# Gated sums of a graph layer in fp32: whole messages and nodes in place of three bf16 pieces, packed register words

**Trace summary.** How to read it: one execution, slowest core, us unless ns; L and a number is a source line. 1 busy time by engine, 2 the same in 40 slices (tenths; PEclk the granted TensorE clock), 3 DMA queues, 4 the chain that set the end, 5 groups by cost and what they waited for, 6 DMA issues and landing times. The chain is left out here.

```text
span 7098.5 us, 95387 instructions
## 1 busy us (share of the span) xinstructions
PE 4295.2 (61%) x21707; PEld 3657.6 (52%) x21713; DVE 3081.5 (43%) x8742; ACT 760.5 (11%) x1705; POOL 4260.5 (60%) x4362
## 2 busy tenths in 40 slices
PE   3465666455555677777767777766666654333333
PEld 1343444344444577777646676655555554333333
DVE  5565666555555455555425555552222212222222
ACT  2222222000000111111110000001111000000000
POOL 0577777777777577777507777753222100777776
PEclk9766666555555555555555555555555555555555
DMA  6111111321111211111211111124444321111112
GB/s 167 35 38 38 38 38 39 46 44 39 39 39 39 31 38 38 38 38 37 32 40 20 20 20 20 20 21 133 129 131 123 107 71 55 39 39 39 39 39 37
DMA packets 490705, 360.86 MB, mean 51 GB/s; under 512 B 378243, under 2 KB 421118, under 8 KB 490421
## 3 DMA queue, kind: packets, MB, share of 16 engines
q0 software_dynamic: 132672, 166.85, 12.3%
q1 hardware_dynamic: 354545, 192.05, 10.5%
q10 hardware_dynamic: 3460, 1.63, 0.1%
HBM read 273.28 MB, written 86.95 MB: 51 GB/s over the span
## 5 line engine op out<-in xcount | busy, mean ns | idle before, releaser
L922 POOL DMA_INDIRECT sum_rows<-table,sum_stage x2496 | 2417.9, 969 | 1222.8 <-issue 688.1
L1048 PE MATMUL sum_acc<-sum_scaled,sum_onehot 128*128 128x48 f32 (+1 forms) x3328 | 806.4, 417 | 910.6 <-DVE sum_scaled L966 910.6
L1048 PEld LDWEIGHTS sum_acc<-sum_scaled,sum_onehot 128*128 128x128 f32 x3328 | 741.4, 328 | 1004.0 <-issue 1004.0
L1048 PE MATMUL sum_acc<-sum_rows,sum_onehot 128*128 128x49 f32 x3328 | 806.3, 417 | 685.5 <-DMA sum_rows<-table,sum_stage 685.4
L1048 PEld LDWEIGHTS sum_acc<-sum_rows,sum_onehot 128*128 128x128 f32 x3328 | 741.3, 328 | 821.7 <-issue 821.7
L922 POOL DMA_INDIRECT sum_rows<-table_r,sum_stage x832 | 790.5, 950 | 467.4 <-issue 252.8
L808 POOL DMA_INDIRECT sorted<-edge,at x816 | 796.0, 975 | 279.3 <-issue 255.1
L937 DVE TENSOR_SCALAR sum_onehot<-iota,edge 128x128 f32<-128x128 f32 x3328 | 769.0, 309 | 144.5 <-DVE edge_top L960 59.9
L1243 PE MATMUL gated_acc<-gated_window,gated_onehot 128*128 x1440 | 430.9, 300 | 313.2 <-issue 313.2
L890 ACT CAST sum_stage<-edge 128x4 int32 (+1 forms) x832 | 162.6, 197 | 3535.9 <-PE sum_acc L1048 3435.3
L1019 PE MATMUL sum_side<-max_rows,ident 128*128 x1664 | 424.8, 437 | 0.0
(11 more groups left out here) (340 smaller groups left out, 5443.3 us busy)
## 6 DMA issues: line engine op xcount, KB each, us to landing
gated_window<-parts SPq DMA_DIRECT2D x90, 588.0 KB
sum_rows<-table,sum_stage POOLq DMA_INDIRECT x2496
parts<-gated_parts SPq DMA_DIRECT2D x52, 588.0 KB
gated_lanes<-lane_rows SPq DMA_DIRECT2D x52, 512.0 KB
sorted<-sentinel SPq DMA_DIRECT2D x32, 728.0 KB, 13.3
gated_gate<-sorted SPq DMA_DIRECT2D x52, 384.0 KB, 5.6
attr<-in_edge_attr_dram SPq DMA_DIRECT2D x100, 160.0 KB
sum_rows<-table_r,sum_stage POOLq DMA_INDIRECT x832
```

The source lines that it names most:

```text
L922: pool.indirect_dma_start(rows[h][:, u, :], None, table, bass.IndirectOffsetOnAxis(ap=stage[h][:, u:u + 1], axis=0)).then_inc(s_rows[h], 16)
L1048: last = pe.matmul(acc[:, bass.ds(tiles[u], 1), 0:used], onehot[h][:, u, :], scaled[h][:, u, 0:used], start=False, stop=False, skip_group_ ...
```

**Starting point.**

- time, median of 3: 7093.44 us (7092.03 to 7094.95)
- profiled execution: 7100.33 us, span 7098.5 us
- busy in the span: PE 4295.2 us, PEld 3657.6, DVE 3081.5, POOL 4260.5, ACT 760.5
- granted TensorE clock, mean: 0.538
- stretch 4715 to 4770 us (end of the third edge pass, then the join): PE busy 28.49 us, clock 0.50
- stretch 4900 to 5550 us (spreads and gathers): PE busy 444.21 us, PEld 374.53, DVE 154.87, POOL 185.43, clock 0.50
- stretch 5620 to 5900 us (gathers alone): PE busy 165.35 us, PEld 149.07, DVE 41.19, clock 0.50

**Reference program.**

```python
gate = silu(edge_attr @ W1.T + b1) @ W2.T + b2
gate = gate + adapt_logit                       # one number per edge
cw = where(distances < CUTOFF, 0.5 * (cos(pi * distances / CUTOFF) + 1), 0)
mj = node_mult[dst]
msg = gate * h[dst] * (cw * mj)[:, None]
agg = segment_sum(msg, src, num_segments=N)
tot = segment_sum(mj, src, num_segments=N)
x = h + agg / clip(tot, 1e-08, None)[:, None]
# then a layer norm
```

**Modification.** Nodes, one-hot masks and messages of the gated phase become fp32, so a slot is spread by one matmul in place of three, and a pair is summed by one in place of two. The conversions into pieces on ScalarE, VectorE and GpSimd go, and messages are stored whole (196 bytes in place of 294). The source of a register also changes: in place of one word for each tile, place and turn, a word holds the tiles of four slots, or place and turn of two pairs; TensorE's queue divides and takes remainders to have them apart.

```diff
-        turned = ring("turned", [P, B, P], BF16)
+        turned = ring("turned", [P, B, P])
-        rem = ring("rem", [P, B, MSG])
-        parts = ring("parts", [P, B, 3, MSG], BF16)
-        window = ring("window", [P, B, 3, MSG], BF16)
-        onehot = ring("onehot", [P, P, B], BF16)
+        window = ring("window", [P, B, MSG])
+        onehot = ring("onehot", [P, B, P])
...
                 def store(g, h):
-                    sp.wait_ge(s_low, g + 1 + 2)
-                    sp.dma_start(pieces[:, bass.ds(g * B, B), :], parts[h][:, :, :, :].rearrange("p b n f -> p b (n f)")).then_inc(s_put[h], 16)
+                    sp.wait_ge(s_mixed, g * 2 + 4)
+                    sp.dma_start(pieces[:, bass.ds(g * B, B), :], msg[h][:, :, :]).then_inc(s_put[h], 16)
...
                 def spread(g, h):
-                    pe.reg_load(s.tile_regs, s.chunk_tile_i[0:1, bass.ds(g * B, B)])
-                    tiles = [pe.snap(r, min_val=0, max_val=TILES - 1) for r in s.tile_regs]
+                    words = s.word_regs[0:B // PACK]
+                    pe.reg_load(words, s.tile_word[0:1, bass.ds(g * (B // PACK), B // PACK)])
+                    words = [pe.snap(r, min_val=0, max_val=QT ** PACK - 1) for r in words]
...
-                            for k in range(3):
-                                last = pe.matmul(h_ps[n][:, u, 0:F], turned[h][:, n * 8 + u, :], s.h3[:, bass.ds(tiles[n * 8 + u], 1), k, :],
-                                                 start=k == 0, stop=k == 2)
+                            j, k = divmod(n * 8 + u, PACK)
+                            last = pe.matmul(h_ps[n][:, u, 0:F], turned[h][:, n * 8 + u, :], s.h[:, bass.ds(((words[j] // QT ** k) % QT).with_bounds(min_val=0, max_val=TILES - 1), 1), :],
+                                             start=True, stop=True)
...
                 def gather(n, h, turn):
-                    pe.reg_load(s.tile_regs, s.item_acc[0:1, bass.ds(n * B, B)])
-                    at = [pe.snap(r, min_val=0, max_val=5 * ACC - 2 * MSG) for r in s.tile_regs]
-                    pe.reg_load(s.turn_regs, s.item_turn[0:1, bass.ds(n * B, B)])
-                    turns = [pe.snap(r, min_val=0, max_val=B - 1) for r in s.turn_regs]
+                    pe.reg_load(s.word_regs, s.item_word[0:1, bass.ds(n * (B // 2), B // 2)])
+                    words = [pe.snap(r, min_val=0, max_val=(QT * B) ** 2 - 1) for r in s.word_regs]
...
                     for u in range(B):
-                        of = window[h][:, bass.ds(turns[u], 1), :, :].rearrange("p b n f -> p (b n f)")
-                        pe.matmul(flat[:, bass.ds(at[u], 2 * MSG)], onehot[h][:, :, u], of[:, 0:2 * MSG], start=False, stop=False, skip_group_check=True)
-                        last = pe.matmul(flat[:, bass.ds(at[u] + MSG, MSG)], onehot[h][:, :, u], of[:, 2 * MSG:], start=False, stop=False, skip_group_check=True)
+                        word = words[u // 2] // 512 if u % 2 else words[u // 2]
+                        last = pe.matmul(acc[:, bass.ds(word % QT, 1), 0:MSG], onehot[h][:, u, :],
+                                         window[h][:, bass.ds((word // QT) % B, 1), :], start=False, stop=False, skip_group_check=True)
                     last.then_inc(s_added, 1)
...
-            @block.scalar
-            def _(act):
...
-                        act.copy(parts[h][:, :, 0, :], msg[h][:, :, :]).then_inc(s_high, 1)
...
-                        act.copy(parts[h][:, :, 1, :], rem[h][:, :, :]).then_inc(s_middle, 1)
...
-                    dve.tensor_tensor(onehot[h][:, :, :], mid(s.lane_item[:, bass.ds(n, 1), :].rearrange("p n b -> p (n b)"), P), iota_rep[:, :, :], ALU.is_equal).then_inc(s_onehot, 1)
...
-                    dve.tensor_tensor(rem[h][:, :, :], msg[h][:, :, :], parts[h][:, :, 0, :], ALU.subtract).then_inc(s_rem, 1)
+                    dve.tensor_tensor(onehot[h][:, :, :], bc(s.lane_item[:, bass.ds(n, 1), :].rearrange("p n b -> p (n b)"), P), mid(s.iota_b[:, :], B),
+                                      ALU.is_equal).then_inc(s_onehot, 1)
...
-                    if not first:
-                        pool.wait_ge(s_rem, g - 1)
+                    pool.wait_ge(s_put[h], turn * 16 + 16)
...
-                    pool.tensor_tensor(parts[h][:, :, 2, :], rem[h][:, :, :], parts[h][:, :, 1, :], ALU.subtract).then_inc(s_low, 1)
...
-                    split_nodes(dve, s, tmp, steps)
```

More of the change, by code:

```diff
@@ L71 @@
 LAG = 4
-ACC = 512
-ACC_TILES = ACC // (2 * MSG)
+PACK = 4
 NOWHERE = 100.0
@@ L556, in sort_phase @@
         turn_f = sb("item_turn_f", [BLOCKS, B])
-        turn_i = sb("item_turn_i", [BLOCKS, B], I32)
-        acc_i = sb("item_acc_i", [BLOCKS, B], I32)
+        word = sb("item_word_f", [BLOCKS, B // 2])
+        word_i = sb("item_word_i", [BLOCKS, B // 2], I32)
         window = sb("item_window_f", [BLOCKS, 1])
@@ L608, in _ @@
                 sp.dma_start(blocks(d.item_away), away_b[:, :]).then_inc(s_item_out, 16)
-                sp.dma_start(blocks(d.item_turn), turn_i[:, :]).then_inc(s_item_out, 16)
-                sp.dma_start(blocks(d.item_acc), acc_i[:, :]).then_inc(s_item_out, 16)
+                sp.dma_start(d.item_word.rearrange("(n b) -> n b", b=B // 2), word_i[:, :]).then_inc(s_item_out, 16)
                 sp.dma_start(column(d.item_window), window_i[:, :]).then_inc(s_item_out, 16)
-                sp.wait_ge(s_item_out, 80)
+                sp.wait_ge(s_item_out, 64)
             @block.tensor
@@ L788, in _ @@
                 steps.done(dve.tensor_scalar(turn_f[:, :], turn_f[:, :], float(B - 1), None, ALU.min))
[L789 to L796, removed]
+                steps.done(dve.scalar_tensor_tensor(turn_f[:, :], turn_f[:, :], float(QT), source[:, :], ALU.mult, ALU.add))
+                pairs = turn_f[:, :].rearrange("n (w k) -> n w k", k=2)
+                steps.done(dve.scalar_tensor_tensor(word[:, :], pairs[:, :, 1], float(QT * B), pairs[:, :, 0], ALU.mult, ALU.add))
+                dve.tensor_copy(word_i[:, :], word[:, :]).then_inc(s_item, 1)
             @block.gpsimd
@@ L1079, in items_phase @@
         pick = sb("pick", [P, SLOT_BLOCKS, ITEMS], BF16)
+        code = sb("code", [1, SLOTS // PACK])
         field_ps = [ctx.enter_context(nc.psum_tensor(f"items_ps{n}", [P, 4, P], F32)) for n in range(2)]
@@ L1091, in _ @@
                 sp.dma_start(away[:, :], row_of(d.item_away)).then_inc(s_load, 16)
-                sp.dma_start(s.item_turn[:, :], row_of(d.item_turn)).then_inc(s_back, 16)
-                sp.dma_start(s.item_acc[:, :], row_of(d.item_acc)).then_inc(s_back, 16)
+                sp.dma_start(s.item_word[:, :], row_of(d.item_word)).then_inc(s_back, 16)
                 sp.dma_start(s.item_window[:, :], row_of(d.item_window)).then_inc(s_back, 16)
-                sp.wait_ge(s_back, 48)
+                sp.wait_ge(s_back, 32)
                 sp.wait_ge(s_copied, SLOT_BLOCKS)
@@ L1136, in _ @@
                     dve.tensor_scalar(pick[:, b, :], slot_row[:, :], lanes[:, b:b + 1], None, ALU.is_equal).then_inc(s_pick, 1)
+                packed = s.chunk_tile_i[0:1, :].rearrange("a (w k) -> a w k", k=PACK)
+                steps.done(dve.tensor_copy(code[:, :], packed[:, :, PACK - 1]))
+                for k in range(PACK - 2, -1, -1):
+                    steps.done(dve.scalar_tensor_tensor(code[:, :], code[:, :], float(QT), packed[:, :, k], ALU.mult, ALU.add))
+                dve.tensor_copy(s.tile_word[:, :], code[:, :])
                 for n in range(3):
@@ L1139, in _ @@
                     dve.tensor_copy(s.lane_item[:, :, :].rearrange("p n b -> p (n b)")[:, n * third:(n + 1) * third], item_ps[:, n, 0:third])
[L1142 to L1147, removed]
 def gated_phase(nc, s, d):
@@ L1156, in gated_phase @@
         lanes = ring("lanes", [P, B, P], BF16)
-        turned = ring("turned", [P, B, P], BF16)
+        turned = ring("turned", [P, B, P])
         gate = ring("gate", [P, B, F])
         msg = ring("msg", [P, B, MSG])
-        rem = ring("rem", [P, B, MSG])
-        parts = ring("parts", [P, B, 3, MSG], BF16)
-        window = ring("window", [P, B, 3, MSG], BF16)
-        onehot = ring("onehot", [P, P, B], BF16)
-        iota_rep = sb("iota_rep", [P, P, B], BF16)
+        window = ring("window", [P, B, MSG])
+        onehot = ring("onehot", [P, B, P])
         coef = sb("coef", [P, SLOTS])
         h_ps = [ctx.enter_context(nc.psum_tensor(f"gated_h{n}", [P, 8, 64], F32)) for n in range(2)]
-        acc = ctx.enter_context(nc.psum_tensor("gated_acc", [P, 5, ACC], F32))
+        acc = ctx.enter_context(nc.psum_tensor("gated_acc", [P, 32, 64], F32))
         s_lanes, s_gate, s_put, s_win = ([sem(f"{n}{h}") for h in range(2)] for n in ("lanes", "gate", "put", "win"))
-        s_go_on, s_go, s_turned, s_node, s_mixed, s_ready, s_high, s_rem, s_middle, s_low, s_onehot, s_added, s_sum, s_step, s_coef = (
```

(89 more changed lines are left out.)

**After the run.** Change in run time: -3.1%.

The changed kernel takes 6873.89 us, median of 4 runs (6872.51 to 6880.94), against 7094.19 us before on the same chip: a ratio of 0.9691, 95% interval 0.9679 to 0.9703, 220 us faster. That lies inside the range that was given, 119 us above the predicted 6,755.

What follows compares the result with a forecast made beforehand. TensorE's queue was taken to set the pace where the change acts. Savings of 215 (matmuls), 255 (gaps) and 6 us (node passes), 476 in sum, less 130 for unpacking, save about 340: 6,755 us predicted, range 6,590 to 6,950.

Steps and rivals of the forecast that it cites:

- An fp32 matmul goes by in 0.24 us: Spreads and gathers on TensorE: at 0.24 us an fp32 matmul, each stage takes 3.9 us, saving 215 us in all.
- Gaps in proportion to the registers loaded, 255 us saved: Waits ahead of spreads and gathers on TensorE: 0.09 us a register and 0.4 fixed, so fewer registers save 255 us.
- Unpacking gives 130 us back: TensorE's queue: of about 6,500 register operations most hide behind matmuls, 0.02 us of each shows, costing 130 us.
- The way to a slower end that the forecast named: TensorE's queue: no unpacking operation hides, each costs 0.09 us, 590 us together; kernel about 7,210 us; chance of slower 0.10.
- The four passes that split the nodes: Passes splitting the nodes, 1.4 us each: they go, saving 6 us.
- VectorE, the stores and the conversions: VectorE's wider masks, the shorter stores and the removed conversions: claimed to lie off TensorE's path, no size given.

**Why the prediction came out right, with three of its terms wrong.**

**The main cause.** TensorE no longer waits for its own queue, which loads registers and works out addresses ahead of each stage: an fp32 matmul lasts long enough for the queue to do this meanwhile. In the gated phase its waits fell from 426 us, 406 of them for the queue, to 13. The rest of the phase, matmul work above all, grew from 788 us to 982, and not by more, since one fp32 matmul stands in place of two or three bf16 ones. Before, a group of the main loop took 16.6 us, of which 11.3 were matmul work and 5.3 were waits; a gather in the last loop took 8.6 us, 5.0 of work and 3.6 of wait.

Three steps show the parts. With one short (bf16) matmul in place of the pieces, the same registers and only bf16 precision, the kernel took 6674 us, 420 less than before. That is matmul work that went (788 to 353 us); the waits stayed (441 us). A group took 10.5 us and a gather 6.2, so the queue needs at most that. Made fp32, these matmuls need 13.65 us a group and 7.0 a gather, more than the queue, so they set the pace and hide it: 980 us of work, 7 of waits, and the kernel took 6864 us. Packing the words on top gave the changed kernel, 6874 us. So 7094 - 420 + 190 + 10 = 6874. What shows that the waits hang on the length of a matmul: the two kernels with unpacked words make the same matmuls from the same registers and differ in how long a matmul takes (and in the bytes of masks and messages, which nothing on TensorE waits for). With the short ones waits of 1.9 and 3.7 us stand ahead of the stages; with the long ones there is no wait on the queue that matters (1.3 us of idle time ahead of 2,880 records). One thing stays open: in the kernel before, the 48 bf16 matmuls of a spread took 6.3 us and left a wait of 3.4 us ahead of the gather, while 16 fp32 matmuls, 6.8 us, left none. Whether the queue needs as long for a bf16 matmul as the array does, or gets only a few instructions ahead, no run here separates.

**"An fp32 matmul goes by in 0.24 us": too low by a factor of 1.8.** The row of the third edge pass that this was read from counted records, and an fp32 matmul leaves two. 832 slots had 1,664 records in the changed kernel, 0.213 us apart, so a matmul takes 0.43 us, and a spread or a gather 6.8 to 7.2 us, not 3.9. In place of 215 us saved, the matmul work grew: 52 spreads from 6.3 to 6.8 and 90 gathers from about 5 to 6.8 or 7.2, just under 200 us. The page before held the count that would have told it: the two edge passes whose rows are not scaled, with 832 slots each, had 3,328 records.

```profile
L1048 PE MATMUL sum_acc<-sum_rows,sum_onehot 128*128 128x49 f32 x3328 | 806.3, 417 | 685.5 <-DMA sum_rows<-table,sum_stage 685.4
```

The Trainium skill (FP8 and Floating Point Precision, section TensorE Precision Notes) says that true fp32 takes four passes through the array. The trace here shows two records and two weight loads for each matmul; how many passes a record makes no run shows.

**"Gaps in proportion to the registers loaded, 255 us saved": the direction right, the reason wrong.** The forecast took 0.09 us a register and 0.4 fixed as the gap ahead of a stage, whatever the matmuls. Behind bf16 matmuls that held: with the pieces kept and the words packed the gaps were 0.9 us ahead of a spread and 1.2 to 1.4 ahead of a gather, where it gave 0.8 and 1.15. Behind fp32 matmuls the gaps closed altogether, by 413 us of idle time, and not because fewer registers were loaded. With all 48 registers of a group loaded as before and fp32 matmuls the kernel took 6864 us, no slower than with 12. So a gap was not a cost that the loads have whatever stands ahead of them. The Trainium skill (Advanced Engine Details and Errata, section Sequencer Loop) has it that instructions for an engine are put in a queue, and that more of them can be read and queued while a control instruction runs; the fp32 run with 48 registers agrees, with 1.3 us of idle time where the short matmuls left 3.7 us ahead of each gather.

**"Unpacking gives 130 us back": it gave about 10.** The 0.02 us for each of 6,500 register operations stood on no row, and none shows it. Unpacking is not cheap. On the kernel before, with bf16 pieces, packed words made the pairs 0.54 us apart in place of 0.30 and the kernel 140 us slower; with one short matmul they cost 83 us. Behind fp32 matmuls it hides, but for the last loop, where a gather took 7.21 us against 6.97 with unpacked words. The gated phase lasted 994.9 us against 986.7, which is 8 of the 10 us between 6874 and 6864. The intervals of the two ratios (0.9679 to 0.9703 and 0.9658 to 0.969) overlap, so that these 10 us are there is borne by the spacing in the traces more than by the times. The way to a slower end that the forecast named, in which no register operation hides behind the matmuls, was real for bf16 matmuls: the kernel before with packed words took 7234 us.

**The sum.** The forecast was 476 saved and 130 given back. The gated phase shows 413 saved in waits and 194 lost in the rest, which is matmul work above all: 219 saved, what the unpacking cost included. The four passes that split the nodes stand ahead of the phase, and it began 5 us earlier; what follows it took 5 us longer in this trace, as long as the longest of the other traces (1098 to 1103 us). So the term of the matmuls was 409 us too good, the gaps 158 too pessimistic and the unpacking some 120 to 130. That the time fell inside the range is luck: large errors of opposite sign cancelled to 119 us. VectorE, the stores and the conversions were off the path, as forecast: the changed kernel's masks take twice as long and nothing waits for them.

**What to carry to other kernels.**

Where an engine waits with no releaser but its own queue, compare two times for each stage: what the queue needs (make the work short and read the period, which is at least that) and what the work needs. In this kernel the longer one was the period wherever the matmuls were fp32: at most 10.5 us of queue against 13.65 of matmuls gave 13.65, and loading 12 registers a group in place of 48, meant to relieve the queue, bought nothing. Fewer, longer instructions can win though the array works longer. Before a duration is taken from a row, divide its count by the count of operations that the source makes: a matmul can leave more than one record.

**What the hardware showed that was not expected.**

Packing register words saved no time in any pair of runs: it cost 140 us with two or three bf16 matmuls, 83 us with one, and about 10 us behind fp32 matmuls. With the pieces kept, fewer registers loaded did shorten the wait ahead of a gather (from 3.4 to at most 1.4 us), but divisions and remainders on TensorE's queue cost more than that: 0.24 us a pair, which started 0.54 us apart in place of 0.30.

In fp32 TensorE was busy for 794 of the 800 us from 4900 to 5700 us, and the granted clock stayed at 0.50 (1.2 GHz). With the bf16 pieces it had been 0.50 too, where TensorE was busy for 444 of 650 us.
